# Two-layer transformer block on one core: split of the expert weights moved in part to GpSimd, and the order of loads and stores changed around four stage borders

## What was changed

- The first two channel pairs' factor records are loaded into `w` from SyncE's list of the first layer norm, as soon as these two records are stored, and no longer at the start of the pairs stage. The pairs stage still starts when all records are stored.
- In the second layer norm the stores of the normalised rows are issued as the rows are ready, ahead of the 3 MB load and the 18 loads of six experts' weights; the wait for the stores' landing goes to GpSimd in the q/k/v stage.
- In the q/k/v stage v is computed with the tokens on the partitions, so that it is not turned; TensorE does v first in each chunk. The two buffers have a semaphore each, so a buffer waits for its own stores, not for all earlier ones.
- In the experts stage the first four blocks' rows are asked for ahead of the late experts' weights and before the q/k/v stores have landed. ScalarE and VectorE split experts 0 and 1; GpSimd splits the other six, and TensorE waits in each block for its expert's count.

```diff
                     sp.wait_ge(z_done, (c + 1) * per)
                     sp.dma_start(keep_t[:, c * per:(c + 1) * per, :], z[:, c * per:(c + 1) * per, :]
                                  ).then_inc(z_kept, 16)
-                sp.wait_ge(z_kept, 16 * PARTS)
+            start_early(sp, behind)
+            if factors is not None:
+                w, packed, first_stored, turned_in, natural_in = factors
+                sp.wait_ge(*first_stored)
+                for slot in range(2):
+                    load_factors(sp, w, packed, slot, slot, 0, turned_in)
+                for slot in range(2):
+                    load_factors(sp, w, packed, slot, slot, 1, natural_in)
             for done, count in late:
                 sp.wait_ge(done, count)
...
-                sp.dma_start(packed[c], rec[:, c, :, :].rearrange("p r d -> p (r d)").bitcast(F32)).then_inc(stored, 16)
+                sp.dma_start(packed[c], rec[:, c, :, :].rearrange("p r d -> p (r d)").bitcast(F32)
+                             ).then_inc(first_stored if c < 2 else stored, 16)
...
+def load_factors(sp, w, packed, slot, pair, part, done):
+    sp.dma_start(w[slot][:, 4 * part:4 * part + 4, :].rearrange("p r d -> p (r d)").bitcast(F32),
+                 packed[pair][:, 4 * part * D:4 * (part + 1) * D]).then_inc(done, 16)
...
-            def load(slot, turn, part, done):
-                part_rows = slice(4 * part, 4 * part + 4)
-                sp.dma_start(w[slot][:, part_rows, :].rearrange("p r d -> p (r d)").bitcast(F32),
-                             packed[turn % pairs][:, 4 * part * D:4 * (part + 1) * D]).then_inc(done, 16)
-            for slot in range(2):
-                load(slot, slot, 0, turned_in)
-                load(slot, slot, 1, natural_in)
...
-        v_t = sb("v_t", [P, 2, CHUNK], F32)
-        v_rows = [sb(f"v_rows{i}", [P, 4, HEADS, HD], F32) for i in range(2)]
-        ps = ctx.enter_context(nc.psum_tensor("qkv_ps", [P, 6, CHUNK], F32))
-        v_ps = ctx.enter_context(nc.psum_tensor("qkv_v_ps", [P, 2, CHUNK], F32))
+        v_rows = [sb(f"v_rows{i}", [P, TILES, D], F32) for i in range(2)]
+        ps = ctx.enter_context(nc.psum_tensor("qkv_ps", [P, 4, CHUNK], F32))
...
-            sp.sem_inc(stored, 16)
+            for par in range(2):
+                sp.sem_inc(stored[par], 16)
             with sp.Fori(0, CH // 2, 1) as half:
-                c0 = half * 2
                 for par in range(2):
-                    c = c0 + par
+                    c = half * 2 + par
+                    sp.wait_ge(v_ready, V0 + c * 2 + 2)
+                    sp.dma_start(v_tok.rearrange("(t p) n -> p t n", p=P)[:, bass.ds(c * TILES, TILES), :],
+                                 v_rows[par][:, :, :]).then_inc(stored[par], 16)
                     sp.wait_ge(low_ready, LOW0 + c * 4 + 4)
                     for dst, src in ((qk_high, high[par]), (qk_low, low[par])):
                         sp.dma_start(dst.rearrange("(j p) n -> p j n", p=P)[:, :, bass.ds(c * CHUNK, CHUNK)],
-                                     src[:, :, :].bitcast(F32)).then_inc(stored, 16)
-                    sp.wait_ge(v_ready, 1 + c * 2 + 2)
-                    sp.dma_start(v_tok.rearrange("(t p) n -> p t n", p=P)[:, bass.ds(c * 4, 4), :],
-                                 v_rows[par][:, :, :, :].rearrange("p t h e -> p t (h e)")).then_inc(stored, 16)
+                                     src[:, :, :].bitcast(F32)).then_inc(stored[par], 16)
...
-            pe.sem_inc(turned, 1)
             pe.wait_ge(w_split, 3)
-            with pe.Fori(0, CH, 1) as c:
-                for j, (which, ct) in enumerate(((2, 0), (2, 1), (0, 0), (0, 1), (1, 0), (1, 1))):
-                    if j < 2:
-                        pe.wait_ge(high_ready, HIGH0 + c * 6 - 6 + j + 1)
-                    else:
-                        pe.wait_ge(low_ready, LOW0 + c * 4 - 4 + j - 1)
+            for c in range(CH):
+                par = c % 2
+                for i in range(TILES):
+                    if i % 2 == 0 and c >= 2:
+                        pe.wait_ge(v_ready, V0 + c * 2 - 4 + i // 2 + 1)
+                    tok = slice(c * CHUNK + i * P, c * CHUNK + (i + 1) * P)
+                    n = 0
+                    for k in range(KT):
+                        for z, w in ((zh, w_high), (zh, w_low), (zl, w_high)):
+                            last = nc.tensor.matmul(v_ps[par][:, i // 2, i % 2 * D:(i % 2 + 1) * D], z[:, k, tok],
+                                                    w[:, 2, k, :], start=(n == 0), stop=(n == 5))
+                            n += 1
+                    if i % 2 == 1:
+                        last.then_inc(v_done, 1)
+                for j in range(4):
+                    if c >= 1:
+                        pe.wait_ge(low_ready, LOW0 + c * 4 - 4 + j + 1)
                     n = 0
                     for k in range(KT):
                         for w, z in ((w_high, zh), (w_high, zl), (w_low, zh)):
-                            last = nc.tensor.matmul(ps[:, j, :], w[:, which, k, ct * P:(ct + 1) * P],
-                                                    z[:, k, bass.ds(c * CHUNK, CHUNK)], start=(n == 0), stop=(n == 5))
+                            last = nc.tensor.matmul(ps[:, j, :], w[:, j // 2, k, j % 2 * P:(j % 2 + 1) * P],
+                                                    z[:, k, c * CHUNK:(c + 1) * CHUNK], start=(n == 0), stop=(n == 5))
                             n += 1
                     last.then_inc(proj_ready, 1)
-                pe.wait_ge(high_ready, HIGH0 + c * 6 + 2)
-                pe.wait_ge(v_ready, 1 + c * 2)
-                for ct in range(2):
-                    for j in range(4):
-                        last = nc.tensor.transpose(v_ps[:, ct, j * P:(j + 1) * P], v_t[:, ct, j * P:(j + 1) * P],
-                                                   ident[:, :])
-                    last.then_inc(turned, 1)
         @block.scalar
         def _(act):
-            act.sem_inc(high_ready, HIGH0)
+            act.sem_inc(v_ready, V0)
             act.wait_ge(w_in, 48)
             for i in range(3):
                 nc.scalar.activation(w_high[:, i, :, :], raw[:, i, :, :], ACT.Copy).then_inc(w_rounded, 1)
             with act.Fori(0, CH // 2, 1) as half:
-                c0 = half * 2
                 for par in range(2):
-                    c = c0 + par
-                    act.wait_ge(turned, 1 + c * 2)
-                    for j in range(2):
-                        act.wait_ge(proj_ready, c * 6 + j + 1)
-                        nc.scalar.activation(v_t[:, j, :], ps[:, j, :], ACT.Copy).then_inc(high_ready, 1)
-                    act.wait_ge(stored, 16 + c0 * 48)
+                    c = half * 2 + par
+                    act.wait_ge(stored[par], 16 + half * 48)
+                    for i in range(2):
+                        act.wait_ge(v_done, c * 2 + i + 1)
+                        nc.scalar.activation(v_rows[par][:, 2 * i:2 * i + 2, :],
+                                             v_ps[par][:, i, :].rearrange("p (t n) -> p t n", t=2),
+                                             ACT.Copy).then_inc(v_ready, 1)
                     for j in range(4):
-                        act.wait_ge(proj_ready, c * 6 + j + 3)
-                        nc.scalar.activation(high[par][:, j, :], ps[:, j + 2, :], ACT.Copy,
+                        act.wait_ge(proj_ready, c * 4 + j + 1)
+                        nc.scalar.activation(high[par][:, j, :], ps[:, j, :], ACT.Copy,
                                              scale=(HD ** -0.5 if j < 2 else 1.0)).then_inc(high_ready, 1)
         @block.vector
         def _(dve):
             dve.sem_inc(low_ready, LOW0)
-            dve.sem_inc(v_ready, 1)
             for i in range(3):
                 dve.wait_ge(w_rounded, i + 1)
                 nc.vector.tensor_tensor(w_low[:, i, :, :], raw[:, i, :, :], w_high[:, i, :, :].bitcast(F32),
                                         ALU.subtract).then_inc(w_split, 1)
             with dve.Fori(0, CH // 2, 1) as half:
-                c0 = half * 2
                 for par in range(2):
-                    c = c0 + par
-                    dve.wait_ge(stored, 16 + c0 * 48)
+                    c = half * 2 + par
+                    dve.wait_ge(stored[par], 16 + half * 48)
                     for j in range(4):
-                        dve.wait_ge(high_ready, HIGH0 + c * 6 + j + 3)
-                        nc.vector.scalar_tensor_tensor(low[par][:, j, :], ps[:, j + 2, :],
+                        dve.wait_ge(high_ready, c * 4 + j + 1)
+                        nc.vector.scalar_tensor_tensor(low[par][:, j, :], ps[:, j, :],
                                                        (HD ** -0.5 if j < 2 else 1.0), high[par][:, j, :].bitcast(F32),
                                                        ALU.mult, ALU.subtract).then_inc(low_ready, 1)
-                    for ct in range(2):
-                        dve.wait_ge(turned, 1 + c * 2 + ct + 1)
```

(108 more changed lines are left out.)

## What the kernel has to compute

```python
x = x + attn(layernorm(x), u, v)             # x: (4, 1024, 256) f32; u, v: (1024, 256); 16 channels of 64
x = x + dense(layernorm(x)) + sparse(layernorm(x))
def attn(z, u, v):                           # per batch and channel c, SCALE = 0.03125
    qu, qv = z @ u.T * SCALE, z @ v.T * SCALE
    q = sigmoid(qu @ qv.T)                   # 1024 x 1024
    return (q @ qv) @ u + (q.T @ qu) @ v     # times SCALE
def dense(z):                                # 16 heads of 16, causal
    h = z + rmsnorm(softmax(mask(z@wq @ (z@wk).T / 4)) @ (z@wv) @ wo, attn_norm_w)
    return h + rmsnorm((silu(h @ w1) * (h @ w3)) @ w2, ff_norm_w)
def sparse(z):                               # 8 experts, the best 2 of each token
    p = softmax(z @ router_w); topw, topi = top_k(p, 2)
    eo[t, e] = (silu(z[t] @ ew1[e]) * (z[t] @ ew3[e])) @ ew2[e]      # 256 -> 256 -> 256
    return rmsnorm(sum_k topw[:, k] * eo[t, topi[t, k]], moe_norm_w)
```

## The kernel as it stood

| what | value |
|---|---|
| time, median of 3 (lowest to highest) | 3625.21 us (3624.21 to 3626.86) |
| profiled execution: its own time, span | 3625.56 us, 3623.8 us |
| busy in the span: PE, DVE, ACT, POOL | 94%, 37%, 48%, 9% |
| first layer norm's last instruction ends | 37.5 us |
| second layer norm: last normalised rows ready, last arithmetic ends | 2296.9 us, 2299.4 us |
| router stage: first instruction | 2316.9 us |
| q/k/v stage: first matmul, last transfer issued | 2361.0 us, 2456.4 us |
| experts: first weight split, first expert matmul | 2456.9 us, 2472.9 us |
| stores of q, k, v; scattered rows | 21.0 MB; 64 transfers of 128 KB |
| DMA rate in the fullest slices of 2276 to 2500 us | 350 to 371 GB/s |
| experts: 72 blocks, first expert matmul to the stage's end near 2648 us | 2.4 us a block |
| GpSimd elsewhere: difference of 128x512, copy of 128x512 | 1274 ns, 611 ns |

### Profiler output for the unedited kernel

The page is one execution under the profiler, slowest core; times in us unless marked ns, Lnnn a source line. Parts: engine busy times, 40 slices in busy tenths (PEclk is TensorE's granted clock), DMA queues, the critical chain, the costliest instruction groups (busy, mean ns, idle before and its releaser), DMA issues. The chain is left out here.

```text
span 3623.8 us, 53432 instructions
## 1 busy us (share of the span) xinstructions
PE 3390.9 (94%) x19900; PEld 2035.2 (56%) x19900; DVE 1346.1 (37%) x3131; ACT 1724.9 (48%) x2453; POOL 325.6 (9%) x412
## 2 busy tenths in 40 slices
PE   5999999999999999999999999387979999988997
PEld 3555555555555555555555555266855555557886
DVE  3221222222222222222122211335467778856565
ACT  4454444444444444444444545125526556664433
POOL 0010000000100001100000100060011111122211
PEclk9999999999999999999999999688969999999998
DMA  7000000100000100000100000374343444322222
GB/s 267 12 30 13 18 18 12 41 30 24 30 18 12 39 26 30 24 18 18 36 18 30 24 18 1 119 266 147 105 91 52 58 63 62 43 88 76 66 62 77
DMA packets 186711, 197.75 MB, mean 55 GB/s; under 512 B 78592, under 2 KB 156288, under 8 KB 185472
## 3 DMA queue, kind: packets, MB, share of 16 engines
q1 hardware_dynamic: 178176, 169.53, 17.7%
q0 software_dynamic: 8320, 25.17, 2.1%
HBM read 120.99 MB, written 73.40 MB: 54 GB/s over the span
## 5 line engine op out<-in xcount | busy, mean ns | idle before, releaser
L585 ACT ACTIVATE probs<-f_ps 128x1024 f32<-128x1024 f32 x1024 | 979.3, 1024 | 1099.7 <-PE f_ps L460 1099.7
L472 PE MATMUL acc<-probs,nat 128*64 128x512 f32 x4096 | 963.3, 602 | 0.0
L472 PEld LDWEIGHTS acc<-probs,nat 128*64 128x64 f32 x4096 | 259.8, 136 | 497.9 <-issue 388.0
L460 PE MATMUL f_ps<-uv_high 64*128 64x512 f32 x2048 | 443.8, 430 | 0.0
L1078 ACT ACTIVATE att_probs<-att_st 128x1024 f32<-128x1024 f32 (+3 forms) x384 | 293.6, 811 | 247.6 <-PE att_st L995 247.3
L460 PE MATMUL f_ps<-uv_low,uv_high 64*128 64x512 f32 x2048 | 403.9, 391 | 0.0
L460 PE MATMUL f_ps<-uv_high,uv_low 64*128 64x512 f32 x2048 | 401.6, 388 | 0.0
L978 PE MATMUL att_s<-att_k_stack,att_q_stack 96*128 96x512 f32 (+2 forms) x768 | 276.6, 411 | 34.6 <-DMA att_q_stack<-qk_low 21.8
L637 DVE TENSOR_TENSOR total<-misc,total 128x512 f32<-128x512 f32 x125 | 86.5, 692 | 510.9 <-PE misc L490 510.9
L1117 DVE CUSTOM_DVE_ANT_0 att_unused<-att_s,att_mask 128x512 bf16<-128x512 f32 (+3 forms) x512 | 236.7, 487 | 83.7 <-PE att_s L978 80.1
L616 DVE TENSOR_SCALAR proj<-misc 128x512 f32<-128x512 f32 x128 | 88.5, 692 | 470.1 <-PE misc L502 470.1
(11 more groups left out here) (241 smaller groups left out, 4370.1 us busy)
## 6 DMA issues: line engine op xcount, KB each, us to landing
w<-packed_factors SPq DMA_DIRECT2D x64, 512.0 KB, 3.8
sorted_rows<-zeros SPq DMA_DIRECT2D x72, 128.0 KB, 1.9
moe_rows<-sorted_rows SPq DMA_DIRECT2D x72, 128.0 KB, 2.0
sorted_out<-moe_res SPq DMA_DIRECT2D x72, 128.0 KB, 1.7
packed_factors<-factor_records SPq DMA_DIRECT2D x8, 1024.0 KB, 8.2
qk_high<-qkv_high SPq DMA_DIRECT2D x8, 1024.0 KB
qk_low<-qkv_low SPq DMA_DIRECT2D x8, 1024.0 KB
att_k_stack<-qk_high SPq DMA_DIRECT2D x32, 256.0 KB, 6.1
```

The source lines that it names most:

```text
L460: last = nc.tensor.matmul(f_ps[:, RUN_OF[s][1], h, :], mine[part, kind, part_rows], other[part, 1 - kind, cols], start=(n == 0), stop=(n = ...
L472: last = nc.tensor.matmul(acc[h * R:(h + 1) * R, :], nat[par][:, kind, blk, h * R:(h + 1) * R], probs[:, n % 2, i, h, :], start=(blk == 0) ...
L585: nc.scalar.activation(probs[:, n % 2, i, :, :], f_ps[:, i, :, :], ACT.Sigmoid).then_inc(probs_ready, 1)
```

## Forecast, written ahead of the run

TensorE was taken to bound the kernel inside the stages, the change touching four borders where it idles. Terms -6 +2 -9 -5 +2 = -16 us gave 3609 us, 8 in 10 between 3598 and 3619.

## On the chip

The edit hardly moved the run time (-0.47%).

The changed kernel takes 3610.51 us (median of 5, 3606.43 to 3613.63) against 3626.86 us (median of 5, 3624.21 to 3630.28) before. The ratio is 0.9953, 95% interval 0.9939 to 0.9968: faster by 0.3% to 0.6%, about 16 us. The profiled execution took 3610.26 us with a span of 3608.5 us.

A forecast was written before the change was run, and what follows sets the result against it.

The forecast's parts named there:

- q/k/v: q/k/v stage: TensorE's 11.2 us wait for buffers and the turns of v go, DMA sets a floor; about 9 us shorter.
- the turns of v: q/k/v stage: 64 small matmuls that turn v vanish; listed within the 9 us gain, without a size of their own.
- the late rows: Experts' start: first rows arrive 12.7 us into the stage; asked for ahead of late weights, still behind last stores, 5 us less.
- Start: Start of the pairs stage: TensorE waits 8.9 us for w; asked for earlier, it lands shortly after the record stores, -6 us.
- Second layer norm: Border to the router: issuing 18 expert loads takes SyncE 20.6 us, now only after the last rows' store; 2 us lost.
- DMA as the floor: q/k/v stage: 21 MB of stores and 8.4 MB of scattered rows need some 83 us at 350 GB/s.
- Experts: Start of the experts stage: first rows, asked for ahead of the late weights, come earlier; 5 us taken off.
- the split's move: Experts: ScalarE's rounding falls from eight times 1.47 us to two; GpSimd needs some 5.6 us per expert, nobody waits.
- GpSimd beside VectorE and one more wait in each block: Experts stage: one more register wait in each of 72 blocks, and GpSimd beside VectorE, cost perhaps 2 us.
- way to the other side: Experts: rows as late as before, GpSimd slows VectorE's chain some 0.3 us per block; 3635 us; chance of slower 0.06.

## Review

### Why the prediction was right, and where its terms missed

The forecast was 3609 us, faster; measured were 3610.51 us. At each border the wait that the forecast named was there, and the sign of the sum was right. Two borders were only half explained, though: of q/k/v the turns of v were listed as a gain, and of the experts only the late rows were priced and not the splits. The terms missed in both directions and cancelled in part, so that it is luck that the sum lies within 2 us of the measured time.

**Main cause.** Of the 15.3 us between the two profiled spans, 14.2 come from two borders. 7.0 us come from the q/k/v stage (96.0 to 89.0 us), because each store buffer waits only for its own stores, so that DMA no longer runs dry. 7.2 us come from the start of the experts (16.0 to 8.8 us), because the first rows are asked for ahead of the late weights and the stores' landing, and because GpSimd has taken over six of the eight splits; only the two together shorten it by that much. The start of the kernel gave another 5.0 us, and 3.2 us were lost again in attention and behind it.

**Start, forecast -6 us, measured -5.0.** The first `w` was loaded behind the record stores in place of after the stage's start, and TensorE's wait for it fell from 8.9 to 3.8 us. Of the 5.0 us, 3.7 were left at the first matmul of the channel turns' scores (63.68 against 59.98 us). The first matmuls come earlier, but more of them are slow: 0.63 us each until 47.5 us and 0.39 us after, before until 48.8 us. The profile shows a granted clock of 1.00 from 40 to 52 us in both kernels, so it does not say why. The length of this slow stretch is not fixed: in the five traced kernels with the early load of `w` the first score matmul came at 58.98 to 62.44 us, in the two without it at 63.47 and 63.68. The early load is thus worth 1 to 5 us there, and the profiled execution of the changed kernel is one of the better ones.

**Second layer norm, forecast +2 us, measured +0.6.** The forecast read the wait of 17.5 us ahead of the router not as the landing of the stores, but as the time in which SyncE issues 18 loads; that has to end before the stage is left. This was right as the limit after the change: the wait was 18.1 us and ended 0.5 us behind the last load. With the 18 loads issued from the router's stage instead, it fell to 0.3 us and the kernel to 3593.07 us. Before, the landing did count: 6.3 us passed between the last store's issue and the router. The change took nearly all of it away and lost it again by starting the loads some 11 us later in the stage. The size missed because the loads took 19.2 us to issue and not 20.6, and because the last store was issued 12.7 us into the stage, where the forecast took 12.9.

**q/k/v, forecast -9 us, measured -7.0.** The forecast named DMA as the floor and this held, but put it at 83 us (29.4 MB at 350 GB/s are 84) without the slower start: in the first 13 us, before the stores of the first chunk fill the queue, DMA moved 62 to 226 GB/s. From then on the changed kernel moves 328 to 381 GB/s without a break, where the kernel before broke off three times. The -9 fits a floor of 83 us under the window of 91.5 us from which the rate was read; the whole stage was 96.0 us, from which the same floor would have given 13. A start that was 4.5 us too short and a floor that was 6 us too low cancelled in part. The Trainium skill, "SBUF — State Buffer", section "A bandwidth-pool intuition that's wrong (but worth ruling out)", gives about 358 GB/s between HBM and a core; this trace is near it, with a mean of 349 GB/s over the slices after the start and single slices up to 381.

The cause of the gain is the semaphore that each buffer has for itself. That change alone, made in the kernel before, brought the stage from 96.0 to 88.5 us, and the kernel to 0.9977 of its time (interval 0.9967 to 0.9987). The new way to compute v took 10.8 us of work off TensorE and is worth nothing beside it (88.5 against 89.0 us); under the old wait it was worth 3.6 us. That the turns of v vanish was listed as a gain in the forecast; beside the semaphores it was none.

**Experts, forecast -5 us, measured -7.2.** Before, two things held the first expert matmul: the rows, turned 12.6 us into the stage, and the eighth split, ready at about 15.4 us. Taken away alone, neither is worth much: with early rows and all eight splits on ScalarE and VectorE the border stayed at 15.8 us, with the splits on GpSimd and late rows it was 13.4 us, with both 8.8 us. The forecast named the split's move but priced only the rows, and by that pricing it missed that the rows alone would have given 0.2 us. It also priced the queue ahead of the rows right in kind but too long: they were turned 6.2 us into the stage. In the changed kernel SyncE's last q/k/v store had been issued 4.7 us before the stage began, in place of 0.5 us, so less may have been queued ahead of the rows; no run isolated this.

**GpSimd beside VectorE and one more wait in each block, forecast +2 us, measured 0.** From the first expert matmul to attention's first it took 207.9 us before and 207.8 us after. GpSimd needed 5.0 us for an expert (3.50 us for the difference, 1.47 us for the copy), where on average nine blocks of some 2.4 us pass, and nobody waited for it. The forecast's way to the other side, VectorE slowed by 0.3 us in each block, did not come about. The two engines hinder each other only at the stage's start:

```profile
2447.26 6.65 DVE L1596 TENSOR_TENSOR moe_w_low<-moe_w_raw,moe_w_high 128x1536 fp32r<-128x1536 f32 x2 [10.19 <-ACT moe_w_high L1550]
2447.30 5.00 POOL L1454 TENSOR_TENSOR moe_w_low<-moe_w_raw,moe_w_high 128x1536 fp32r<-128x1536 f32 x1
...
2451.95 1.11 PE L1463 MATMUL moe_rows_t<-ident,moe_rows 128*128 128x128 f32 x4 [21.79 <-DMA moe_rows<-sorted_rows]
2452.25 2.99 POOL L1452 CAST moe_w_high<-moe_w_raw 128x1536 fp32r<-128x1536 f32 x1
2452.67 0.81 ACT L1529 ACTIVATE moe_z_high<-moe_rows_t 128x256 fp32r<-128x256 f32 x2 [4.07 <-PE moe_rows_t L1463]
...
2453.83 0.74 DVE L1578 TENSOR_TENSOR moe_z_low<-moe_rows_t,moe_z_high 128x256 fp32r<-128x256 f32 x2
```

The durations of VectorE's two splits one by one (ns: shortest, median, longest; first and last start in us):

```profile
L1596 DVE TENSOR_TENSOR moe_w_low<-moe_w_raw,moe_w_high x2: 1759/3367/4975, 2447.3 to 2448.9; 128x1536 fp32r<-128x1536 f32 x2
```

VectorE's first split, begun 0.04 us ahead of GpSimd's, took its usual 1.76 us, and GpSimd's took 5.00 in place of 3.50. VectorE's second, begun at 2448.9 us while GpSimd was still busy, took 4.98 in place of 1.75 and ended at 2453.9 us, 1.6 us after GpSimd's; GpSimd's copy begun meanwhile took 2.99 in place of 1.47. With GpSimd idle every split of VectorE's took 1.75 to 1.76 us. The Trainium skill, "SBUF — State Buffer", section "Who interferes with whom", says that a VectorE instruction with two inputs in SBUF contends with a GpSimd instruction that reads SBUF, and that the port pair they share is an exclusive lock. The trace agrees: each of the three slowed instructions ends about its own usual time (3.3, 1.6 and 1.3 us against 3.50, 1.75 and 1.47) after the other engine's instruction. At the border it cost about 0.7 us: VectorE's low part of the first rows started 1.16 us behind ScalarE's high part, when the second split was over, and 0.42 us behind it where the rows came later.

**Attention, not forecast, +3.2 us.** In both profiles TensorE stops twice inside attention for which the profile names no releaser, 11.9 us together before and 15.8 us after. Over seven kernels' traces these two gaps sum to 11.9 (before), 12.9 (the kernel before with own semaphores), and 13.1, 13.3, 14.0, 15.1 and 15.8 us (the changed kernel and four variants of it). Between the two profiles the 3.9 us of difference cover the loss. But they do not order all the kernels: the stretch from attention's first matmul to the end took 943.0 and 942.1 us in the two kernels without the rest of the change, and 945.1 to 947.1 us in the five with it, among them one with gaps of 13.1 us. So some 2 to 5 us of loss seem to come with the change; what in it causes them stays open, as no run isolated it.

### What to carry to other kernels

When a wait at a stage border seems to be for a transfer's landing, look also at how long the issuing engine's list is: a stage can't be left before its last transfer is issued, and moving the list into the next stage shortened the border by 17.7 us here (33.3 to 15.6 us), where taking away the wait for the landing, with the list now behind the stores, left it as long. Where double-buffered stores bound a stage, give each buffer its own completion semaphore before cutting the compute, and look in the DMA slices for breaks. Where two prerequisites end close together, price them as a pair: one alone gave 0.2 us and the other 2.6 us, both gave 7.2 us.

### What the runs showed of the hardware

Issuing one 256 KB load takes SyncE 0.46 us when little is queued (the q/k/v weights) and 1.06 us on average for 18 of them behind a 3 MB load (19.15 us). The six loads of the late experts, of the same size, took 6.27 us to issue right behind the last q/k/v stores and 2.94 us behind four loads of rows.

A VectorE and a GpSimd subtraction of 128x1536, both with inputs in SBUF, take 1.75 and 3.50 us by themselves. VectorE's, begun 0.04 us ahead of GpSimd's, still took 1.76 us and GpSimd's 5.00; VectorE's next, begun while GpSimd's ran, took 4.98 us.
